# Cross attention with four key segments: the third value block shared by two batches, and the work of a group placed anew

### What does this kernel compute?

```python
# x (128, 128, 320), ctx (128, 128, 512); 20 heads of 16; segments of keys 77, 4, 4, 43
def _sdpa(q, k, v):
    scale = 1.0 / np.sqrt(HD).astype(np.float32)
    s = jnp.einsum('bhqd,bhkd->bhqk', q, k) * scale
    p = jax.nn.softmax(s, axis=-1)
    return jnp.einsum('bhqk,bhkd->bhqd', p, v)
...
q = _heads(hidden_states @ to_q_w)
h_txt = _sdpa(q, _heads(ehs_txt @ to_k_w), _heads(ehs_txt @ to_v_w))
h_obj = _sdpa(q, _heads(ehs_obj @ to_k_object_w), _heads(ehs_obj @ to_v_object_w))
h_oth = _sdpa(q, _heads(ehs_oth @ to_k_others_w), _heads(ehs_oth @ to_v_others_w))
h_ip = _sdpa(q, _heads(ehs_ip @ to_k_ip_w), _heads(ehs_ip @ to_v_ip_w))
out = _merge(h_txt) + SCALE_OBJ * _merge(h_obj) + SCALE_OTH * _merge(h_oth) + SCALE_IP * _merge(h_ip)
out = out @ to_out_w + to_out_b
out = (out + residual) / RESCALE
```

### What was edited?

The third blocks of two batches `s` and `s + 1` (s even) are computed in one go into the four column groups of one bank, within the even batch's call; the odd batch's call has two blocks. The context copies follow: the even one copies both thirds, from partitions 0 to 63 and 64 to 127, the odd one has no third. Beside that the order within a group is changed: value transposes 2 and 3 go from slot 2 to slot 3, the third context projection wholly into slot 4, the copy of its value part (`evacuate_values`) behind the context copies, the roundings of context pieces 0 and 1 from slot 4 to slot 0, the rounding of the second half of the context input from slot 1 to the start of slot 2. At the start of the kernel the first unit's sums are formed earlier, and its two moves are issued ahead of the residual loads and the stores of the small keys. `move` itself is unchanged, it is only defined earlier.

```diff
--- before.py
+++ after.py
@@ -44,4 +44,4 @@
 FIRST = [("q", 0), ("q", 1), ("q", 2), ("kv", 0), ("kv", 1), ("kv", 2)]
-SEQ = [("kv", 3), ("kv", 4), ("q", 0), ("v", 0), ("v", 1), ("q", 1), ("kv", 0), ("v", 2), ("v", 3), ("q", 2),
-       ("kv", 1), ("kv", 2)]
+SEQ = [("kv", 3), ("kv", 4), ("q", 0), ("v", 0), ("v", 1), ("q", 1), ("kv", 0), ("q", 2), ("kv", 1), ("v", 2),
+       ("v", 3), ("kv", 2)]
 LAST = [job for job in SEQ if job not in FIRST]
@@ -281,2 +281,13 @@
 
+            def move(g, u, half):
...
             def load_w(dst, s, which, loaded):
@@ -310,2 +321,4 @@
             sp.dma_start(wo_raw[CT:CT + 1, 2, :], bo.rearrange("(a c) -> a c", a=1)).then_inc(w_o_loaded, 16)
+            move(0, 0, 0)
+            move(0, 0, 1)
             sp.wait_ge(small_freed, N_SMALL)
@@ -317,13 +330,2 @@
 
-            def move(g, u, half):
...
             def body(g):
@@ -336,4 +338,5 @@
                     load_small(g + 1)
-                move(g, 0, 0)
-                move(g, 0, 1)
+                if not (isinstance(g, int) and g == 0):
+                    move(g, 0, 0)
+                    move(g, 0, 1)
                 finish(g - 1, 0)
@@ -432,2 +435,4 @@
                     pool.memset(v_flat, 0.0).then_inc(v_pad_cleared, 1)
+                if n == 2 and live(g + 1, G):
+                    c_low(g + 1, 1)
                 if live(g, G):
@@ -436,2 +441,3 @@
                     if live(g - 1, G):
+                        oT_low(g - 1, 0)
                         oT_low(g - 1, 1)
@@ -440,6 +446,4 @@
                         x_low(g + 1, 2)
-                if n == 1:
-                    if live(g + 1, G):
-                        c_low(g + 1, 0)
-                        c_low(g + 1, 1)
+                if n == 1 and live(g + 1, G):
+                    c_low(g + 1, 0)
                 if n == 2 and live(g - 1, G):
@@ -447,7 +451,4 @@
                     oT_low(g - 1, 3)
-                if n == 4:
-                    if live(g, G):
-                        oT_low(g, 0)
-                    if live(g + 2, G):
-                        x_low(g + 2, 0)
+                if n == 4 and live(g + 2, G):
+                    x_low(g + 2, 0)
 
@@ -489,4 +490,2 @@
                                            scale=parity[0:CT, a:a + 1])
-
-                    act.activation(vT[CT:P, 0, :, :], tokens[CT:P, :, :], ACT.Copy).then_inc(job_emptied, 1)
                 else:
@@ -494,2 +493,8 @@
 
+            def evacuate_values(g):
+
+                ps = job_ps[bank_of(g, ("kv", 2))]
+                act.activation(vT[CT:P, 0, :, :], ps[CT:P, :].rearrange("p (b t) -> p b t", b=NB), ACT.Copy)\
+                   .then_inc(job_emptied, 1)
+
             def c_high(g, i):
@@ -536,5 +541,11 @@
 
-                after(act, oT_lo_made, b - 1)
-                act.activation(oT_raw[:, s % 2, 0:2, :], ring[:, 0:2 * S].rearrange("p (k s) -> p k s", k=2), ACT.Copy)
-                act.activation(oT_raw[0:CT, s % 2, 2, :], ring[0:CT, 2 * S:3 * S], ACT.Copy).then_inc(oT_copied, 1)
+                after(act, oT_lo_made, b - s % 2)
+                raw = oT_raw[:, s % 2, 0:2, :]
+                first = act.activation(raw, ring[:, 0:2 * S].rearrange("p (k s) -> p k s", k=2), ACT.Copy)
+                if s % 2 == 0:
+                    for i in range(2):
+                        third = act.activation(oT_raw[0:CT, i, 2, :], ring[i * CT:(i + 1) * CT, 2 * S:3 * S], ACT.Copy)
+                    third.then_inc(oT_copied, 1)
+                else:
+                    first.then_inc(oT_copied, 1)
 
@@ -545,3 +556,4 @@
 
-                after(act, y_filled, b - 1)
+                if s >= 2:
+                    after(act, y_filled, b - 1)
                 act.activation(oT[0][:, s % 2, :, :], oT_raw[:, s % 2, :, :], ACT.Copy).then_inc(oT_hi_made, 1)
@@ -558,5 +570,5 @@
                 evacuate(0, ("q", i))
+            evacuate(0, ("kv", 0))
             for k in range(CX):
                 x_high(1, k)
-            evacuate(0, ("kv", 0))
             exponent(0, 0)
@@ -569,2 +581,3 @@
             evacuate(0, ("kv", 2))
+            evacuate_values(0)
             act.wait_ge(w_o_loaded, 16 * 3)
@@ -574,2 +587,4 @@
 
+                if n == 2 and live(g + 1, G):
+                    c_high(g + 1, 1)
                 nxt, u = unit_of(g, n + 1)
@@ -578,5 +593,4 @@
                 if n == 0:
-                    if live(g + 1, G) and not (isinstance(g, int) and g == 0):
-                        x_high(g + 1, 1)
-                        x_high(g + 1, 2)
+                    if live(g - 1, G):
+                        oT_high(g - 1, 0)
                     if live(g, G):
@@ -584,3 +598,8 @@
                     copy_pT(g, n, 0)
+                    if live(g - 1, G):
+                        oT_high(g - 1, 1)
                     copy_pT(g, n, 1)
+                    if live(g + 1, G) and not (isinstance(g, int) and g == 0):
+                        x_high(g + 1, 1)
+                        x_high(g + 1, 2)
                     if live(g, G):
@@ -596,2 +615,4 @@
                     copy_pT(g, n, 0)
+                    if live(g, G):
+                        evacuate(g, ("v", 0))
                     copy_pT(g, n, 1)
@@ -599,4 +620,2 @@
                         c_high(g + 1, 0)
-                    if live(g, G):
-                        evacuate(g, ("v", 0))
                     copy_pT(g, n, 2)
@@ -604,9 +623,4 @@
                         evacuate(g, ("v", 1))
-                    if live(g + 1, G):
-                        c_high(g + 1, 1)
                     copy_pT(g, n, 3)
                 if n == 2:
-                    if live(g - 1, G):
-                        oT_high(g - 1, 2)
-                        oT_high(g - 1, 3)
                     if live(g + 1, G):
@@ -614,2 +628,5 @@
                     copy_pT(g, n, 0)
+                    if live(g - 1, G):
+                        oT_high(g - 1, 2)
+                        oT_high(g - 1, 3)
                     copy_pT(g, n, 1)
@@ -618,7 +635,3 @@
                     copy_pT(g, n, 2)
-                    if live(g, G):
-                        evacuate(g, ("v", 2))
                     copy_pT(g, n, 3)
-                    if live(g, G):
-                        evacuate(g, ("v", 3))
                 if n == 3:
@@ -631,3 +644,7 @@
                     copy_pT(g, n, 2)
+                    if live(g, G):
+                        evacuate(g, ("v", 2))
                     copy_pT(g, n, 3)
+                    if live(g, G):
+                        evacuate(g, ("v", 3))
                 if n == 4:
@@ -638,8 +655,6 @@
                         copy_oT(g, n, 1)
+                    if live(g + 1, G):
+                        evacuate_values(g + 1)
                     copy_pT(g, n, 0)
-                    if live(g, G):
-                        oT_high(g, 0)
                     copy_pT(g, n, 1)
-                    if live(g, G):
-                        oT_high(g, 1)
                     copy_pT(g, n, 2)
@@ -752,4 +767,7 @@
             copy_small(1)
+            sum_up(0, 0)
+            invert(0, 0)
             copy_small(2)
-            slot(0, 0)
+            reduce_max(0, 1)
+            shift(0, 1)
             copy_small(3)
@@ -924,10 +942,10 @@
                 wait_ring(g, at)
-                pe.wait_ge(job_emptied, job_count(gg, ("v", s)))
+                pe.wait_ge(job_emptied, job_count(gg, ("v", s + 1 - s % 2)))
                 pe.wait_ge(tr_copied, NCH * (gg * NU + (3 if s < 2 else 5)))
-                for k in range(3):
+                for k in range(3 if s % 2 == 0 else 2):
                     for e in range(2):
-                        for a in range(4 if k < 2 else 2):
-                            h = 8 * k + 2 * a + e
-                            buf, i = place_of(s, h)
-                            last = pe.matmul(ring_ps[at % 2][a * VW:(a + 1) * VW, k * S:(k + 1) * S], v_pad[:, s, h, :],
+                        for a in range(4):
+                            b, h = (s, 8 * k + 2 * a + e) if k < 2 else (s + a // 2, 8 * k + 2 * (a % 2) + e)
+                            buf, i = place_of(b, h)
+                            last = pe.matmul(ring_ps[at % 2][a * VW:(a + 1) * VW, k * S:(k + 1) * S], v_pad[:, b, h, :],
                                              pT[:, buf * UH + i, :], start=(e == 0), stop=(e == 1))
@@ -994,5 +1012,5 @@
                     transpose_p(g, n, 0)
-                    transpose_p(g, n, 1)
                     if live(g, G):
                         turn_values(g, 0)
+                    transpose_p(g, n, 1)
                     project(g, 1)
@@ -1012,8 +1030,4 @@
                     transpose_p(g, n, 2)
-                    if live(g, G):
-                        turn_values(g, 2)
                     project(g, 2)
                     transpose_p(g, n, 3)
-                    if live(g, G):
-                        turn_values(g, 3)
                 if n == 3:
@@ -1028,7 +1042,10 @@
                     transpose_p(g, n, 2)
```

(44 more changed lines are left out.)

### What does the profiler show before the change?

How to read it: one execution, slowest core, us unless ns; L and a number is a source line. 1 busy time by engine, 2 the same in 40 slices (tenths; PEclk the granted TensorE clock), 3 DMA queues, 4 the chain that set the end, 5 groups by cost and what they waited for, 6 DMA issues and landing times.

```text
span 1620.5 us, 45021 instructions
## 1 busy us (share of the span) xinstructions
PE 1552.6 (96%) x16248; PEld 1357.7 (84%) x16248; DVE 1287.6 (79%) x1744; ACT 1132.2 (70%) x1926; POOL 983.1 (61%) x779
## 2 busy tenths in 40 slices
PE   6979999999999999999999999999999999999996
PEld 2568888888888888888888888888888888888886
DVE  1578888888888888888888888888888888888883
ACT  1257777767777776777777777777677777777764
POOL 1356656566756657665656766665667566576643
PEclk9999999999999999999999999999999999999997
DMA  7064444455454455444444544545554543554433
GB/s 271 10 213 170 166 185 161 182 183 188 171 181 175 153 200 187 175 169 184 167 167 183 194 172 174 188 153 190 183 183 165 192 173 151 195 196 174 170 135 138
DMA packets 106592, 282.30 MB, mean 174 GB/s; under 512 B 11393, under 2 KB 56898, under 8 KB 102466
## 3 DMA queue, kind: packets, MB, share of 16 engines
q1 hardware_dynamic: 106562, 281.88, 47.3%
HBM read 90.56 MB, written 23.51 MB: 70 GB/s over the span
## 4 chain that ended last, share of the span: by engine, by line
PE 81%; ACT 9%; issue 4%; DMA 4%; SPq 2%; DVE 0%; ACTq 0%; POOL 0%; DVEq 0%
PE job_ps L817 18%; PE job_ps L795 12%; PE ring_ps L914 12%; PE s_ps L879 10%; PE ring_ps L947 8%; PE job_ps L848 5%; PE ring_ps L932 5%; DMA probs_r<-probs 3%; PE job_ps L834 3%; ACT pT L528 2%; ACT k_T L488 2%; PE job_ps L864 2%; PE ring_ps L774 2%; PE job_ps L851 2%; PE job_ps L820 1%
## 5 line engine op out<-in xcount | busy, mean ns | idle before, releaser
L398 POOL TENSOR_TENSOR probs<-probs,rl 128x1232 f32<-128x1232 f32 x320 | 579.0, 1832 | 210.1 <-DVE rl L703 210.1
L660 DVE TENSOR_REDUCE m_seg<-s_ps 128x16 f32<-128x1232 f32 x320 | 355.8, 1155 | 239.1 <-PE s_ps L879 239.1
L528 ACT ACTIVATE pT<-ring_ps 128x512 f32<-128x512 f32 x640 | 375.1, 599 | 178.5 <-PE ring_ps L914 173.9
L914 PE MATMUL ring_ps<-ident_r,probs_r 128*128 128x128 f32 x2560 | 320.7, 255 | 38.0 <-ACT oT_raw L539 16.0
L674 DVE TENSOR_TENSOR probs<-s_ps,m_seg 128x1232 f32<-128x1232 f32 x320 | 354.3, 1150 | 0.0
L692 DVE TENSOR_REDUCE l_seg<-probs 128x16 f32<-128x1232 f32 x320 | 353.2, 1148 | 0.9 <-ACT probs L512 0.9
L914 PEld LDWEIGHTS ring_ps<-ident_r,probs_r 128*128 128x128 f32 x2560 | 276.0, 145 | 78.3 <-issue 23.0
L512 ACT ACTIVATE probs<-probs 128x2048 f32<-128x2048 f32 x160 | 306.3, 1914 | 7.0 <-DVE probs L678 7.0
L817 PE MATMUL job_ps<-c,w 128*128 128x312 f32 x1860 | 304.8, 313 | 0.0
L817 PEld LDWEIGHTS job_ps<-c,w 128*128 128x128 f32 x1860 | 268.2, 188 | 20.6 <-issue 20.6
L408 POOL TENSOR_TENSOR oT<-oT_raw,oT 128x384 fp32r<-128x384 f32 x128 | 128.5, 1016 | 175.7 <-ACT oT L547 175.5
(11 more groups left out here) (67 smaller groups left out, 1556.7 us busy)
## 6 DMA issues: line engine op xcount, KB each, us to landing
probs_r<-probs SPq DMA_DIRECT2D x320, 512.0 KB, 2.9
c_in<-in_cT SPq DMA_DIRECT2D x32, 1024.0 KB, 6.0
x_raw<-in_xT SPq DMA_DIRECT2D x32, 768.0 KB, 4.3
x_res<-in_x SPq DMA_DIRECT2D x128, 160.0 KB, 2.7
out<-y_all SPq DMA_DIRECT2D x128, 160.0 KB, 3.0
small<-small_scratch SPq DMA_DIRECT2D x31, 80.0 KB, 5.6
small_scratch<-pT SPq DMA_DIRECT2D x1, 2400.0 KB, 10.8
c_few<-in_cT_small SPq DMA_DIRECT2D x1, 768.0 KB, 6.6
```

Source lines behind the costliest of these rows:

```text
L398: pool.tensor_tensor(pr[:, :, a:e], pr[:, :, a:e], r[:, :, s:s + 1].broadcast_to((P, UH, e - a)), ALU.mult)
L528: act.activation(pT[:, h:h + QH, :], ring[:, :].rearrange("p (h s) -> p h s", h=QH), ACT.Copy)\
L660: dve.tensor_reduce(m_seg[:, :, k:k + 1], s_heads[:, :, a:e], axis=AX.X, op=ALU.max).then_inc(max_reduced, 1)
L914: last = pe.transpose(ring_ps[at % 2][:, k * S:(k + 1) * S].bitcast(fp32r), probs_r[:, q * QH + k, :], ident_r[:, :])
```

### What were the times without the change?

| | before |
|---|---|
| median of 3 runs | 1627.5 us (1620.8 to 1628.76) |
| the profiled execution | 1622.33 us, span 1620.5 us |
| PE busy | 1552.6 us, 96% |
| PE weight load busy | 1357.7 us, 84% |
| DVE busy | 1287.6 us, 79% |
| ACT busy | 1132.2 us, 70% |
| POOL busy | 983.1 us, 61% |
| `values` (L932) on PE | 181.7 us, 5120 records |
| PE idle before L914, most of it released by | 38.0 us, the context copy L539 16.0 us |

### What was predicted before the run?

TensorE, busy 96% of the span, was taken to bound the steady part, so what leaves its list shortens the run. 1627.5 - 26 (packing) - 4 (opening) = 1597.5 us, range 1587 to 1614.

### Faster or slower?

The edit cost 1.4% of the run time.

| | before | after |
|---|---|---|
| median | 1627.64 us (1620.8 to 1628.76, 4 runs) | 1648.37 us (1646.96 to 1650.1, 4 runs) |
| ratio after to before | | 1.0137, 95% interval 1.0107 to 1.0166 |
| the profiled execution | 1622.33 us, span 1620.5 us | 1648.32 us, span 1646.5 us |
| PE, ACT, POOL busy | 1552.6, 1132.2, 983.1 us | 1539.2, 1145.7, 981.0 us |

The account below looks back on a forecast made before the run.

Parts of the forecast that it names:

- The rest moves.: Pieces placed anew over the slots: priced at nothing, since only what leaves TensorE's list was taken to shorten the run.
- 0.8 us less that was forecast: Each group of four batches: packing saves about 0.8 us, the fifth slot keeping about 0.35; 26 us in all.
- The rival named in the forecast: First slot: first context piece's rounding on GpSimd, behind the 3.63 us scaling, 1.5 us late per group; about 1645 us; slower 0.04.
- 0.6 us of slack: First slot: the first context piece's rounding on GpSimd ends some 0.6 us before the projection wants it.
- its own row: Trace rows the forecast cited for that rounding, where the projection wants the first context piece at 851.57.
- 29 forecast: Value matmuls: ten rounds of 12 per pair of batches, about 0.46 us less, 64 pairs, 29 us.
- 0.35 us earlier than before, as forecast: Fifth slot: 2.95 us from the context piece's end to the first transpose in place of 3.3; about 0.35 us kept.
- the 0.46 us: Value matmuls of one pair of batches: ten rounds in place of 12, about 0.46 us less.
- 4 us forecast: Opening: the first moved probabilities are sent ahead of the stores, counted as a gain of 4 us.
- The 6.98 us wait for the moved probabilities: Opening: a wait of 6.98 us for the first moved probabilities, from which the forecast counted 4 us gained.

### Why was the prediction wrong?

The change packs the third value blocks of two batches, shortens the opening, and places work anew over the five slots of a group of four batches. Forecast were 1597.5 us, and 1648.37 us were measured (1627.64 before). The main cause is the new order: with it alone, packing and opening as before, the kernel took 1673.67 us against 1623.98, 50 us more. Packing alone made 3.5 us more, the new opening alone 14 us less.

**The step that failed is the one on the order: "The rest moves."** It took TensorE, 96% busy, for the bound, its pieces end to end, and so priced a piece that goes from one slot to another at nothing. But a slot of TensorE also ends on other engines' lists. Slot by slot, against 0.8 us less that was forecast, a group became 1.27 us longer (49.01 us for 47.74):

- Slot 3 falls little as work leaves it. Its last probability transpose waits for the output addition at the end of VectorE's list, and starts no sooner than 9.26 us after the slot's scores (9.53 in the kernel before). 1.15 us of context matmuls went from slot 3 to slot 4. With that move alone, in a kernel of the old order, slot 3 fell by 0.31 us and slot 4 grew by 1.23, and the time rose by 27 us (1603.89 to 1631.01). In the kernel after slot 4 grew from 9.17 to 9.96. Slot 3 was given two value transposes, one of them behind that wait, and stayed at 10.08 (10.03 before); putting that one ahead of the wait alone gained 11 us (1648.37 to 1637.48).
- Slot 0 grew by 0.57 us. GpSimd works in order. Its scaling starts 2.7 us after the slot's scores in both kernels, since it stands behind an instruction that waits for ScalarE (8.53 us in the kernel after, the last 2.45 of them with the scaling ready). The context piece that the projection needs used to be done ahead of both and now comes behind them, 0.5 us late. Moving the waiting instruction behind the piece gained 17 us (1631.61). Putting the piece's rounding back also made slot 0 8.98 us, but then slot 4 took 10.36 us.
- Slot 2 lost about 0.7 us of transposes and gained as much in waiting, 0.60 us of it for GpSimd. ScalarE's rounding of half the context input had been put behind the last copy of slot 1 and came 0.5 us later; with it came the scaling and the projection. Putting the roundings of that slot back gained 14 us (1634.32); that also moved two other roundings of ScalarE, which no run took apart.
- The three edits that gained (value transpose ahead of the wait, waiting instruction behind the piece, roundings of slot 2 back) together gave 1607.59 us, 41 us less, the sum of the three. That kernel's group is 47.65 us, about what it was before. TensorE's work alone, counted into the slots as the forecast did, would give 46.9; of the difference 0.24 us is in slot 1 and 0.14 in slot 3, which end on VectorE's addition, and 0.35 in slot 2, which ends on a copy of ScalarE (below).

**The rival named in the forecast came true in kind.** It said that the rounding of the first context piece behind the scaling could come 1.5 us late, for about 1645 us, and it had a chance of 4%. The forecast counted 0.6 us of slack for it, and that count was wrong by its own row: the scaling starts at 847.06 there, scaling and one piece take 5.0 us (799.10 to 804.09 in the same trace), which ends at 852.05, 0.5 us after the 851.57 at which the projection wants it. Slack would need the scaling to start earlier, and it cannot while it stands behind the instruction that waits for ScalarE. It was late by 0.5 us, in one of four places where the order cost; that the total came near 1645 us all the same is chance.

**The packing.** Its price was nearly right: value matmuls fell by 27.1 us (29 forecast). A pair of batches takes 2.39 us for ten full rounds, 0.239 us each, and took 2.81 us for eight full rounds and four with two column groups, which leaves 0.22 us for one of the latter. So a round with two column groups costs nearly what one with four costs. By the Trainium skill, page "TensorE: Matmul & The Clock Gate", Part 3, Packing small matmuls, a pack spans one matmul and some 4 ns for each further one; the trace agrees, 0.239 us for four against 0.22 for two. What it is worth depends on the copies behind it. Alone, in the old order, the even context copy has a third part more, the wait for it grew from 0.52 to 1.22 us, and the kernel took 3.5 us more. With the value part copied behind the context copies, the transposes of slot 4 come 0.35 us earlier than before, as forecast. But the late copy brought that, not the packing: they start 2.99 us after the values with both, 2.75 us with the late copy alone and 3.33 us before. The packing's own share is in the length of slot 4, 9.15 us with both and 9.32 with the late copy alone. In slot 1 only half of the 0.46 us came, since VectorE's addition sets that slot's end too. Beside the late value copy and the new opening, the packing is worth 12 us (1603.89 with it, 1616.19 without).

**The opening** was mis-sized, to the better: 4 us forecast, 14 us measured alone. The 6.98 us wait for the moved probabilities went, and so did 6.5 us that I had not counted: the first key copies no longer stand behind a rounding that waits for a transfer, and the first scores begin at 30.73 us in place of 37.21.

**Slot 2 with its roundings put back** is 9.25 us and not the 8.9 that the removed transposes would give. The trace shows why: its last probability transpose waits for ScalarE's copy of the third one, which stands behind the key copies and ends 8.72 us after the scores (8.74 before). No run moved those key copies to test it.

The parts that pay make a faster kernel: packing, opening and the late value copy in the old order take 1603.89 us, and with the key copies split around the context copies 1593.92 us, ratio 0.9812 to before.

### What carries over to other kernels?

In a kernel of slots, cut the trace at the instruction that opens each slot and compare the slot lengths: a piece moved out of a slot that ends on another engine's list gives little there and costs its length where it goes (1.15 us moved, 0.31 gained and 1.23 lost here), and the busiest engine's share (96% here) does not show it. Put work ahead of the instruction that waits, not behind it. In an in-order queue a new instruction's slack is counted from the instruction ahead of it that waits last (8.53 us idle here, with ready work behind it), not from when the engine falls idle. And before an edit is blamed or praised, write down each engine's order with it and without: one that moves a line of the program can leave the order as it was.

### What did the runs show of the hardware that was not expected?

The first queries matmuls, 12 records (eight of 128x512, four of 64x512), took 10.35 us in the kernel before, 8.12 us after and 7.50 us in the kernel of 1603.89 us, with the same instructions. The granted clock does not show it: from 8 to 20 us it is 1.00 in all three. What made them differ stays open. It left little behind: with the new opening the third queries matmul of the second group began between 95.75 and 98.56 us in every run, and between 96.85 and 98.53 where these matmuls took 10.3 us.

The clock does show at the first scores. Before, TensorE stood idle for 6.92 us ahead of them, and they took 2.09 us; the granted clock was 0.50, the lower of its two levels, from 37 to 40 us. After, it stood idle for 1.35 us, and they took 1.15 us; the granted clock was 1.00 from 20 to 37 us.
